# One middle stage written out call by call: a new order on every engine of an adaLN transformer block

**Trace summary.** One profiled execution on the slowest core, in us unless ns is written; L12 is line 12 of the kernel. 1 busy time (PEld: TensorE's weight loads), 2 busy tenths in 40 slices (PEclk: granted clock), 3 DMA queues, 4 the chain that ended last, 5 costly groups with the idle time before them and its releaser, 6 DMA issues.

```text
span 1877.3 us, 31810 instructions
## 1 busy us (share of the span) xinstructions
PE 1717.3 (91%) x11538; PEld 979.0 (52%) x11538; DVE 1399.4 (75%) x2617; ACT 1105.2 (59%) x2066; POOL 1141.8 (61%) x1062
## 2 busy tenths in 40 slices
PE   6998899999899879999989997999988998799997
PEld 4775444444477544444357754444436765444443
DVE  5887777776588768777668876777757878677774
ACT  1885436666488543566658843465666874356664
POOL 2783257667577235766758723676685862377666
PEclk8999889999899988999989999999998999899999
DMA  5000350010200035001110014400111002420101
GB/s 177 2 2 1 127 148 12 18 43 12 79 2 2 23 120 135 9 18 43 35 57 2 2 35 148 96 18 10 43 57 35 2 2 82 140 57 18 35 18 45
DMA packets 56011, 89.54 MB, mean 48 GB/s; under 512 B 13224, under 2 KB 31912, under 8 KB 53036
## 3 DMA queue, kind: packets, MB, share of 16 engines
q1 hardware_dynamic: 54704, 87.45, 15.9%
q10 hardware_dynamic: 1152, 0.07, 0.0%
HBM read 49.29 MB, written 35.72 MB: 45 GB/s over the span
## 4 chain that ended last, share of the span: by engine, by line
PE 68%; DVE 14%; ACT 9%; POOL 5%; issue 3%; DMA 1%; ACTq 0%; POOLq 0%; SPq 0%; DVEq 0%
PE PS L1371 12%; PE PS L1517 12%; PE PS L1505 10%; DVE MXP L1016 6%; PE PS L1530 6%; PE PS L1269 5%; PE PS L1449 3%; PE PS L1277 3%; PE PS L1294 3%; PE PS L1304 3%; ACT HT L620 2%; PE PS L1420 2%; ACT HTR L623 2%; PE PS L1439 2%; ACT PR L809 1%
## 5 line engine op out<-in xcount | busy, mean ns | idle before, releaser
L583 POOL TENSOR_TENSOR TS<-PR 128x1024 f32<-128x1024 f32 (+1 forms) x256 | 573.3, 2239 | 302.2 <-ACT PR L809 284.7
L1016 DVE TENSOR_REDUCE MXP<-PS 128x1 f32<-128x512 f32 x960 | 598.3, 682 | 180.5 <-PE PS L1371 177.5
L809 ACT ACTIVATE PR<-PS 128x512 f32<-128x512 f32 x960 | 504.6, 601 | 363.2 <-PE PS L1505 359.9
L1371 PE MATMUL PS<-KOP,QOP 96*128 96x512 f32 x960 | 421.2, 450 | 45.1 <-DVE MXP L1016 43.3
L1505 PE MATMUL PS<-QOP,KOP 97*128 97x512 f32 x960 | 377.1, 406 | 12.7 <-ACT PR L809 12.7
L1371 PEld LDWEIGHTS PS<-KOP,QOP 96*128 96x128 f32 x960 | 184.2, 192 | 309.4 <-DVE MXP L1016 221.2
L1517 PE MATMUL PS<-PR,V 128*32 128x512 f32 x1920 | 274.8, 607 | 0.0
L1505 PEld LDWEIGHTS PS<-QOP,KOP 97*128 97x128 f32 x960 | 180.6, 191 | 77.9 <-ACT PR L809 50.2
L1530 PE MATMUL PS<-TS,ones 128*32 128x512 f32 x960 | 133.2, 592 | 5.4 <-POOL TS L583 5.4
L1304 PE MATMUL PS<-PB,QKT 64*128 64x256 f32 x1536 | 126.8, 298 | 1.4 <-DVE VE L903 1.0
L514 POOL TENSOR_SCALAR PK<-XSK 128x1024 f32<-128x1024 f32 x64 | 67.2, 1050 | 99.8 <-ACT XSK L679 99.4
(11 more groups left out here) (152 smaller groups left out, 2639.7 us busy)
## 6 DMA issues: line engine op xcount, KB each, us to landing
KOP<-k_scr SPq DMA_DIRECT2D x84, 256.0 KB, 6.5
k_scr<-QKS SPq DMA_DIRECT2D x64, 256.0 KB, 3.0
QOP<-q_scr SPq DMA_DIRECT2D x180, 64.0 KB, 2.0
q_scr<-QKS SPq DMA_DIRECT2D x40, 256.0 KB, 2.8
X<-in_L_attn_x_dram SPq DMA_DIRECT2D x16, 512.0 KB, 4.9
out_dram<-X SPq DMA_DIRECT2D x16, 512.0 KB, 3.3
QOP<-MXT SPq DMA_DIRECT2D x224, 0.5 KB
KOP<-QKS SPq DMA_DIRECT2D x36, 64.0 KB, 2.1
```

The source lines that it names most:

```text
L583: g.tensor_tensor(sums(k)[:, 0:len(stage)], pair[:, :, 0], pair[:, :, 1], ALU.add).then_inc(S["psum_t"], 1)
L809: a.activation(PR[:, k % 2, w, q], bank(score_bank(p, n, w, q)), ACT.Exp).then_inc(S["ex"], 1)
L1016: v.tensor_reduce(MXP[:, u % 2, i, kc:kc + 1], bank(max_bank(p)), AX.X, ALU.max).then_inc(S["am_rd"], 1)
L1371: mm(bank(max_bank(p)), QOP[0:96, u % QS6, i * P:(i + 1) * P], KOP[0:96, h % KS6, kc * CH:(kc + 1) * CH], start=True, stop=True).then_inc( ...
```

**Starting point.**

| | before |
|---|---|
| time, median of 3 | 1877.01 us (1876.91 to 1877.34) |
| profiled execution: time, span | 1879.5 us, 1877.3 us |
| TensorE busy | 1717.3 us, 91% |
| VectorE busy | 1399.4 us, 75% |
| ScalarE busy | 1105.2 us, 59% |
| GpSimd busy | 1141.8 us, 61% |
| mean granted TensorE clock | 0.968 of full |
| chain of waits | PE 68%, DVE 14%, ACT 9%, POOL 5%, issue 3%, DMA 1% |

**Reference program.**

```python
h = _layernorm(x) * (1 + ca) + sa
x = x + ga * favor_attention(h, Wq, Wk, Wv, Wo, bo, proj)     # 16 heads, 64 random features
h = _layernorm(x) * (1 + cb) + sb
x = x + gb * ffn(h, ...)

# favor_attention, end of it
num = einsum('bhtm,bhmd->bhtd', phiQ, KV)
den = einsum('bhtm,bhm->bht', phiQ, Ksum)[..., None] + EPS
out = einsum('btd,ed->bte', merged(num / den), Wo) + bo

# ffn: four "experts", expert e owns tokens e*512..(e+1)*512 and sees the first m = 256 >> e columns
xn = _layernorm(h_e, norm_w, norm_b)[..., :m]
q, k, v = xn @ q_w[:, :m].T + q_b, xn @ k_w[:, :m].T + k_b, xn @ v_w[:, :m].T + v_b
attn = softmax(q @ k.T * 256 ** -0.5)                         # 8 heads, all 2048 keys
out_e = (attn @ v)[..., :m] @ o_w[:m, :m].T + o_b[:m]
```

**Change tried.** The middle stage was a loop over chunks on each engine, with the same shifted pattern in every turn. Now each engine's calls are written out one by one. The denominators of a chunk (`sums_of`) stand one chunk ahead of its numerators; the order in which the ring of banks is used is a written list; the early maxima go in groups of three, and all 16 of the first unit stand inside the middle stage (12 before). `LOOK`, the number of maxima ahead of the first slot, falls from 24 to 22. The first two score matmuls stand in front of the last early maxima, and the wait for all low parts behind them. The load of the second head's keys moves in among the stores of the last chunk. `high_part`, `low_part` and `second_qk` do what the functions with a list did, for one block.

```diff
-    LOOK, EARLY = 24, 4
-    INSIDE = (NC - 1) * EARLY
+    LOOK = 22
...
-            qk = [("q", s, n) for n, _ in blocks(s)]
-            return [("x", s, h) for h in range(2)] + qk[:2] + [("v", s, 0)] + qk[2:] + [("v", s, 1)]
...
-        order = [kind for s in range(NC) for kind in kinds(s)]
+        order = [("x", 0, 0), ("x", 0, 1), ("v", 0, 0), ("q", 0, 0), ("v", 0, 1), ("q", 0, 1), ("x", 1, 0),
+                 ("q", 0, 2), ("x", 1, 1), ("v", 1, 0), ("q", 1, 3), ("v", 1, 1), ("q", 1, 4), ("x", 2, 0),
+                 ("q", 1, 5), ("x", 2, 1), ("v", 2, 0), ("q", 2, 6), ("q", 2, 7), ("q", 2, 8), ("q", 2, 9),
+                 ("x", 3, 0), ("v", 2, 1), ("x", 3, 1), ("q", 3, 10), ("v", 3, 0), ("v", 3, 1), ("q", 3, 11),
+                 ("q", 3, 12)]
...
+                        if s == NC - 1 and t == 0:
+                            sp.wait_ge(*stored(b, n))
+                            load_k(1)
...
-                load_k(1)
...
+                deviations(1, 0)
+                deviations_again(1, 0)
+                deviations(1, 1)
+                deviations_again(1, 1)
...
-                for it in range(NC + 3):
-                    first, third, late = it < NC, 0 <= it - 2 < NC, 0 <= it - 3 < NC
-                    if first:
-                        sums_out(it)
-                    if third:
-                        normal(it - 2, 0)
-                    if first:
-                        numerators_out(it, 0)
-                    if third:
-                        normal(it - 2, 1)
-                    if late:
-                        second_values(it - 3, 1)
-                    if first:
-                        spread(it, 0)
-                    if third:
-                        high_qk(it - 2, blocks(it - 2)[:2])
-                    if first:
-                        numerators_out(it, 1)
-                        spread(it, 1)
-                    if third:
-                        second_values(it - 2, 0)
-                        high_qk(it - 2, blocks(it - 2)[2:])
-                    if 0 <= it - 1 < NC:
-                        centred(it - 1, 0)
-                        centred(it - 1, 1)
+                sums_out(0)
+                numerators_out(0, 0)
+                numerators_out(0, 1)
+                spread(0, 0)
+                spread(0, 1)
+                sums_out(1)
+                spread(1, 0)
+                numerators_out(1, 0)
+                numerators_out(1, 1)
+                spread(1, 1)
+                sums_out(2)
+                centred(0, 0)
+                centred(0, 1)
+                normal(0, 0)
+                normal(0, 1)
+                spread(2, 0)
+                numerators_out(2, 0)
+                second_values(0, 0)
+                spread(2, 1)
+                high_part(0, 0)
+                numerators_out(2, 1)
+                sums_out(3)
...
+                high_part(2, 0)
+                second_values(2, 0)
+                centred(3, 0)
+                high_part(2, 1)
+                high_part(2, 2)
+                high_part(2, 3)
+                centred(3, 1)
+                normal(3, 0)
+                normal(3, 1)
+                second_values(2, 1)
+                high_part(3, 0)
+                second_values(3, 0)
+                high_part(3, 1)
+                second_values(3, 1)
+                high_part(3, 2)
 
                 def upper_rows(p):
 
...
-                for it in range(NC + 3):
-                    first, second, third = it < NC, 0 <= it - 1 < NC, 0 <= it - 2 < NC
-                    if it >= 4:
-                        maxima((it - 4) * EARLY, (it - 3) * EARLY)
-                    if first:
-                        reciprocals(it)
-                    if second:
-                        modulated(it - 1, 1)
-                    if third:
-                        low_parts(it - 2, blocks(it - 2)[:2])
-                    if first:
-                        merged(it, 0)
-                    if second:
-                        statistics_of_h(it - 1, 0)
-                    if first:
-                        merged(it, 1)
-                    if second:
-                        statistics_of_h(it - 1, 1)
-                    if first:
-                        residual(it, 0)
-                    if third:
-                        low_parts(it - 2, blocks(it - 2)[2:])
-                    if first:
-                        statistics_of_x(it, 0)
-                        residual(it, 1)
-                        statistics_of_x(it, 1)
-                        modulated(it, 0)
-
-                maxima((NC - 1) * EARLY, LOOK)
...
+                reciprocals(2)
+                modulated(1, 0)
+                residual(1, 1)
+                statistics_of_h(1, 0)
+                statistics_of_x(1, 1)
+                low_part(0, 0)
+                merged(2, 0)
+                modulated(1, 1)
+                statistics_of_h(1, 1)
+                residual(2, 0)
+                merged(2, 1)
+                statistics_of_x(2, 0)
+                reciprocals(3)
+                low_part(0, 1)
+                modulated(2, 0)
+                low_part(0, 2)
+                residual(2, 1)
+                merged(3, 0)
+                statistics_of_x(2, 1)
+                merged(3, 1)
+                statistics_of_h(2, 0)
+                modulated(2, 1)
+                low_part(1, 0)
+                statistics_of_h(2, 1)
+                residual(3, 0)
+                residual(3, 1)
+                low_part(1, 1)
+                statistics_of_x(3, 0)
+                statistics_of_x(3, 1)
+                low_part(1, 2)
+                modulated(3, 0)
+                statistics_of_h(3, 0)
+                modulated(3, 1)
+                low_part(2, 0)
+                statistics_of_h(3, 1)
+                maxima(0, 3)
+                low_part(2, 1)
+                low_part(2, 2)
+                low_part(2, 3)
+                maxima(3, 6)
+                maxima(6, 9)
+                low_part(3, 0)
+                maxima(9, 12)
+                maxima(12, 15)
+                maxima(15, 16)
+                low_part(3, 1)
+                low_part(3, 2)
+                maxima(MAXU, LOOK)
                 for k in range(SLOTS):
...
-                for it in range(NC + 2):
-                    first, third = it < NC, 0 <= it - 2 < NC
-                    if first:
-                        sums_of(it)
-                    if third:
-                        second_transposes(it - 2, 0)
-                    if first:
-                        numerators(it, 0)
-                    if third:
-                        second_transposes(it - 2, 1)
-                    if first:
-                        sums_turned(it)
-                        numerators(it, 1)
-                    if third:
-                        second_qk(it - 2, blocks(it - 2)[:2])
-                        second_values(it - 2, 0)
-                    if first:
-                        reciprocals_turned(it, 0)
-                    if third:
-                        second_qk(it - 2, blocks(it - 2)[2:])
-                    if first:
-                        reciprocals_turned(it, 1)
-                        projected(it, 0)
-                        projected(it, 1)
-                    if it >= 3:
-                        maxima((it - 3) * EARLY, (it - 2) * EARLY)
-                    if third:
-                        second_values(it - 2, 1)
+                    pe.wait_ge(*freed(b, ("q", s, n)))
+                    for k in range(depth(s)):
+                        last = mm(bank(ring(("q", s, n))), W2T[:, k, w * D + j * P:w * D + (j + 1) * P], XNT[:, k],
+                                  start=k == 0, stop=k == depth(s) - 1)
+                    last.then_inc(S["qp"], 1)
+
+                sums_of(0)
+                numerators(0, 0)
+                sums_turned(0)
+                numerators(0, 1)
+                sums_of(1)
+                reciprocals_turned(0, 0)
+                reciprocals_turned(0, 1)
+                sums_turned(1)
+                projected(0, 0)
+                projected(0, 1)
+                numerators(1, 0)
+                numerators(1, 1)
+                reciprocals_turned(1, 0)
+                sums_of(2)
+                reciprocals_turned(1, 1)
+                numerators(2, 0)
+                sums_turned(2)
+                projected(1, 0)
+                projected(1, 1)
+                second_transposes(0, 0)
+                numerators(2, 1)
+                second_transposes(0, 1)
+                second_values(0, 0)
+                second_qk(0, 0)
+                sums_of(3)
+                reciprocals_turned(2, 0)
+                second_values(0, 1)
+                sums_turned(3)
+                projected(2, 0)
+                reciprocals_turned(2, 1)
+                second_qk(0, 1)
+                second_transposes(1, 0)
+                second_qk(0, 2)
```

(156 more changed lines are left out.)

**Effect.** Faster: a run takes 2.4% less time than it did.

The new kernel took 1832.05 us (median of 4, 1829.48 to 1835.99) against 1877.17 us for the old one (1876.91 to 1878.37). The ratio is 0.9756, with a 95% interval of 0.9744 to 0.9768: 45 us less, faster than the forecast range of 1836 to 1871.

What follows compares the result with a forecast made beforehand. The prediction held TensorE nearest to the bound, but late in the middle stage list order was the limit. Four batches of 6 us made 24 us: 1877 - 24 = 1853 us, range 1836 to 1871.

Steps and rivals of the forecast that it cites:

- The direction: Whole kernel: faster, since list order sets the pace late in the middle stage; chance 0.87 of over 0.2% faster.
- two maxima fewer ahead of them, give little, since the maxima are only done later: Before the first slot: having two maxima fewer ahead of it was said to give little; no separate size was stated.
- The mis-sized term: 6 us a batch: Middle stage: of TensorE's 14.55 us idle in the second batch, a little under half, 6 us, was expected back.
- The old maxima, four in a row on three banks: TensorE, middle stage: the fourth maximum waits until VectorE has reduced the first; about 7.8 us of waits.
- a second, separate fault: VectorE, middle stage: idles 7.15 us for a third-chunk block listed first; the last chunk's statistics start only at 690.30.
- The way to the other side: Written lists: one late step holds up everything behind it; a net 2 us a batch would give 1885; slower, chance 0.07.

**Why the prediction was right in its direction and wrong in its size.**

**The cause of the 45 us.** Two small parts of the change carry nearly all of it. Moving the early maxima alone, in threes and all inside the middle stage, took the old kernel from 1877.9 to 1850.9 us (27 us). Setting `LOOK` from 24 to 22 alone took it from 1877.7 to 1861.7 (16 us). Both, with the first scores and the key load moved but the chunks' work in its old order, gave 1837.4. The new order of chunk work on all engines, which is most of the diff, adds 5 us to reach 1832.1, and even these are hardly certain: the intervals of the two ratios (0.9767 to 0.9799 and 0.9744 to 0.9768) touch. The new order does take out idle time: over the four middle stages of the profiled executions TensorE idles 25.1 us with it and 39.9 with the old order. But the same 362 matmuls a stage keep TensorE busy 292.2 us instead of 282.3. The mean granted clock of these stages was 0.95 to 0.98 in the new kernel; with the old order it was 1.00 in two of them, 0.94 and 0.96 in the others. At 1.00 the old order ran the second batch's stage in 78.7 us, the new one, at 0.95, in 79.3. That goes for this pair of executions; whether the new order draws the lower clock is not shown.

**The direction, and why.** The prediction said that no engine was full late in the middle stage and that places in the lists set the pace. That holds: TensorE's busy time over the span changed by 4.5 us only, and its idle time in the second batch's middle stage fell from 14.55 to 5.7 us.

**The step that failed: "two maxima fewer ahead of them, give little, since the maxima are only done later".** So the prediction put the step of `LOOK`, the number of maxima ahead of the first slot, from 24 to 22 at next to nothing. This is the largest miss: alone in the old kernel it measured 16 us. In the profiled execution 9.5 us of that kernel's gain lie in the slots from 8 on and 6.5 in the middle stage; 5.8 more in slots 0 to 7 go for the most part with a higher granted clock there. `LOOK` does not only move two maxima. It sets in which slot each unit's last maximum falls, for all later units. At 24 every second unit ended in the slot in which VectorE also finishes a stage, and TensorE then waited for a bank, up to 0.5 us at a time; these waits in the second batch's slots from 8 on sum to 2.7 us before and 0.7 after, and the six slots in which a stage is finished are the ones that got shorter, by 0.40 to 0.66 us each. With 24 put back in the new kernel the time rose to 1848.7 us, a loss of 16.6. The prediction looked at the middle stage alone, where the change acts by its description, and said nothing of the maxima of later units, 224 of the 240 in a batch.

**The mis-sized term: 6 us a batch, out of the 14.55 us that TensorE idled in the middle stage.** The old maxima, four in a row on three banks, were named as a fault with 7.8 us of waits, and that reading was right: the waits for a bank fell from 8.2 to 0.2 us in the second batch. TensorE's idle time there fell by 8.8 us, and its busy time by 3.9, in part because six maxima now stand behind the first score. Over the four batches the first slots of the attention took 10.5 us longer, so the middle stage gave 48.0 - 10.5 = 37.5 us net in the profiled executions, or 9.4 a batch. What the 6 left out was the stage's end. The old kernel spent 11.1 us between the start of its last low part and the first score, with little but maxima; the new one spends 1.5, since these maxima now stand between the stage's other work.

**Where the credit was misplaced.** The prediction saw a second, separate fault: VectorE idled 7.15 us for a block of the third chunk, because its list asks for that block ahead of the last chunk's statistics, and the cure was to be a new order. But that wait was the first fault once more, passed on. With only the early maxima moved and VectorE's list around that block as before, it was gone, and the last chunk's statistics began 57.6 us into the stage instead of 66.3; the full change brings them to 52.1. TensorE did fill its first 16 us (15.96 us busy, 13.73 before). But the kernel with the old chunk order and everything else new is only 5 us slower. Starting the chunk sooner did not clearly bring its end sooner: the last low part begins 77.7 to 78.0 us into the four stages of the new kernel, and 74.8 to 79.5 us with the old order.

**The way to the other side.** The prediction feared that a step come late would hold up all behind it. One such wait did appear: ScalarE stood 6.5 us for a store queued behind nine loads of queries, and TensorE 2.8 us with it. The gains covered it. How brittle written lists are was seen when the denominators alone were put back: 1872.4 us, 40 us lost, although the old order of all the chunks' work, which has them there too, costs only 5 us.

The Trainium skill, page "Perfetto Trace Analysis", section "Matmul Optimizations", says that all eight PSUM banks should be in use so that work can overlap. Both kernels use all eight in the middle stage, and what counted was how many one loop may fill before it must wait: three banks, and groups of four, made for 8.2 us of waits in one stage.

What is open: groups of three were not tried without the new places of the maxima, so how the 27 us divide between the two is not shown. The first scores in front and the earlier key load were not tried alone. Maxima and `LOOK` alone add to 27 + 16 = 43 us, and with those two parts on top 40 us were measured, so they show no gain; nor was the chunk order tried with the query loads moved off the store's way.

**What to carry to other kernels.**

Count how many results a producer can leave before it must wait for the consumer, and issue in groups of that size; a group of one more puts everything behind it in the list under that wait. A look-ahead constant is a phase: list what else falls in the same slot for each value of it before calling it small. Look also for one fault behind two symptoms: a wait on one engine can be another engine's wait, passed on. And when a list is written out by hand, do not read the worth of one call's place from undoing it there; put it alone into the old kernel as well.

**What the runs showed of the hardware.**

The granted TensorE clock changed between batches of one execution with the same instructions. From the first score to the values of slot 4 the old kernel took 18.85 us in the second batch, at a mean grant of 0.82, and 16.80 us in the third at 1.00, so a dip there costs 2 us a batch. In the middle stage of the kernel with the old chunk order the second batch took 78.69 us at a mean grant of 1.00 and the third 83.45 at 0.94. The Trainium skill, page "TensorE: Matmul & The Clock Gate", part 1, says that the clock has two levels, 1.2 and 2.4 GHz, and that activity lifts it. The records here agree on the two levels: stretches stand at 1.00 or near 0.5, and 0.82 as a mean is a stretch in part at the lower level. The first 41 us of the old middle stage, with 2.65 us idle, ran at 1.00, and its last 51 us, with 11.9 us idle, at 0.87. The longest dip in it starts where TensorE's wait of 4.86 us for a maxima bank ended (677.45):

```profile
677.10:687.30 10.20, 8.02 (x18) 4.96 (x19) 3.66 (x8) 2.52 (x6) 0.00 (x0) 0.52 0.15 48
```

So this wait was followed by 10 us near the lower level; that it caused them is not shown. Idle time alone does not tell when the grant falls: in the kernel with the old chunk order TensorE idled 9.6 us in the second batch's stage, which kept 1.00 throughout.

The parts that no kernel changed still moved by up to 4 us between profiled executions (the rest of the span, 603.7 us in the old kernel, 607.7 with only the maxima moved). A difference of 5 us in this kernel is at the edge of what one profile can place.
